# A delta-rule mixer inside a two-layer block: products between tokens by token instead of by place in a tile

**Profile.** How to read it: one execution, slowest core, us unless ns; L and a number is a source line. 1 busy time by engine, 2 the same in 40 slices (tenths; PEclk the granted TensorE clock), 3 DMA queues, 4 the chain that set the end, 5 groups by cost and what they waited for, 6 DMA issues and landing times.

```text
span 1472.2 us, 24848 instructions
## 1 busy us (share of the span) xinstructions
PE 1346.2 (91%) x10490; PEld 1134.3 (77%) x10490; DVE 903.6 (61%) x1192; ACT 613.0 (42%) x743; POOL 12.0 (1%) x18
## 2 busy tenths in 40 slices
PE   7999999999999997876779999999894859999998
PEld 6888888888888885765557777777653539999997
DVE  5666665665556556591458888888616386544444
ACT  4423333433323222430337777777402234555442
POOL 0000000000000000000000000000100000000000
PEclk9999999999999999796779999999997889999999
DMA  7101001300010031020039999999840124445452
GB/s 268 37 16 34 18 29 44 115 16 29 15 30 15 15 116 57 30 74 17 30 115 342 343 342 331 352 344 340 325 170 7 57 86 167 177 171 189 182 175 96
DMA packets 35471, 195.82 MB, mean 133 GB/s; under 512 B 3504, under 2 KB 3760, under 8 KB 15536
## 3 DMA queue, kind: packets, MB, share of 16 engines
q1 hardware_dynamic: 33040, 185.50, 34.8%
q0 software_dynamic: 2336, 8.91, 1.7%
HBM read 193.88 MB, written 0.52 MB: 132 GB/s over the span
## 4 chain that ended last, share of the span: by engine, by line
PE 84%; DVE 9%; issue 3%; ACT 2%; DMA 2%; POOL 0%; DVEq 0%; SPq 0%; POOLq 0%; ACTq 0%
PE psum L2047 13%; PE psum L450 12%; PE psum L398 12%; PE psum L1482 7%; PE psum L1502 4%; PE psum L1485 4%; PE psum L427 4%; PE psum L489 3%; PE psum L475 3%; PE psum L2029 3%; PE psum L1505 2%; PE psum L2060 1%; PE psum L1879 1%; PE psum L913 1%; PE psum L1514 1%
## 5 line engine op out<-in xcount | busy, mean ns | idle before, releaser
L398 PE MATMUL psum<-arena_r 128*128 128x512 f32 x768 | 241.4, 452 | 8.2 <-ACT arena_r L708 8.2
L1543 DVE TENSOR_TENSOR arena_r<-ring,arena_r 128x2048 fp32r<-128x2048 f32 x96 | 219.7, 2290 | 39.8 <-ACT arena_r L1537 39.6
L1537 ACT CAST arena_r<-ring 128x2048 fp32r<-128x2048 f32 x96 | 183.4, 1912 | 19.9 <-PE psum L1485 10.0
L450 PEld LDWEIGHTS psum<-ring_r,arena_r 128*128 128x128 f32 x1536 | 185.3, 192 | 6.5 <-issue 5.4
L450 PE MATMUL psum<-ring_r,arena_r 128*128 128x256 f32 x1536 | 188.7, 284 | 0.6 <-ACT ring L694 0.6
L2047 PE MATMUL psum<-arena_r 128*128 128x256 f32 x1536 | 184.5, 283 | 1.1 <-DVE arena_r L2106 1.1
L2047 PEld LDWEIGHTS psum<-arena_r 128*128 128x128 f32 x1536 | 184.4, 192 | 1.3 <-issue 1.3
L398 PEld LDWEIGHTS psum<-arena_r 128*128 128x128 f32 x768 | 141.2, 190 | 54.8 <-issue 8.7
L2002 DVE TENSOR_TENSOR arena_r<-ring,arena_r 128x2048 fp32r<-128x2048 f32 x44 | 100.9, 2292 | 117.0 <-ACT arena_r L1997 117.0
L427 PE MATMUL psum<-cst,arena 128*128 128x128 f32 x512 | 133.6, 271 | 0.5 <-DVE arena L590 0.5
L1482 PE MATMUL psum<-arena_r 128*128 128x512 f32 x512 | 132.4, 401 | 1.3 <-issue 1.3
(11 more groups left out here) (301 smaller groups left out, 1691.7 us busy)
## 6 DMA issues: line engine op xcount, KB each, us to landing
ring<-in_stream SPq DMA_DIRECT2D x151, 1024.0 KB, 4.9
arena<-in_ctxT POOLq DMA_DIRECT2D x8, 1024.0 KB, 11.2
arena<-in_ctxT SPq DMA_DIRECT2D x7, 1024.0 KB, 8.8
arena<-in_wk SPq DMA_DIRECT2D x16, 256.0 KB, 2.6
wv_in<-in_wv SPq DMA_DIRECT2D x8, 512.0 KB, 3.5
arena<-in_wq SPq DMA_DIRECT2D x16, 256.0 KB, 2.7
arena<-in_wo SPq DMA_DIRECT2D x2, 1024.0 KB, 6.1
row<-in_rows SPq DMA_DIRECT2D x1, 1320.0 KB, 14.5
```

The lines of the kernel that those rows point to most:

```text
L398: last = nc.tensor.matmul(bank, wk_sb[wp][:, c, :], cx[xp][kb][:, c, :], start=c == wp == xp == 0, stop=c == C - 1 and xp == 1)
L450: last = nc.tensor.matmul(bank[:, q * T:(q + 1) * T], cx[xp][kc // 4][:, c, kc % 4 * P:(kc % 4 + 1) * P], wv_sb[wp][:, c, :], start=c == w ...
L1537: nc.scalar.copy(mwhi[p % MB], ring[k % RING][:, :]).then_inc(moe_hi, 1)
L1543: nc.vector.tensor_tensor(mwlo[p % MB], ring[(BLK_MOE + p) % RING][:, :], mwhi[p % MB].bitcast(fp32), ALU.subtract).then_inc(moe_lo if p < ...
```

**Timings so far.**

| | before |
|---|---|
| time, median of 3 (range) | 1475.56 us (1468.86 to 1477.07) |
| profiled execution: its own time, span | 1474.05 us, 1472.2 us |
| busy: TensorE / VectorE / ScalarE | 91% / 61% / 42% |
| chain that ended last: TensorE / VectorE / issue | 84% / 9% / 3% |

**Reference program.**

```python
def _L0_attn_ref(x, Wq, Wk, Wv, Wo, Wg, Wgk, Wb, bb, A_log, conv_q_w, conv_k_w, conv_v_w, gnorm_w, dt_bias):
    ...
    q = jax.nn.silu(_causal_depthwise_conv(x @ Wq, conv_q_w))
    k = jax.nn.silu(_causal_depthwise_conv(x @ Wk, conv_k_w))
    v = jax.nn.silu(_causal_depthwise_conv(x @ Wv, conv_v_w))
    gk = -jnp.exp(A_log) * jax.nn.softplus(x @ Wgk + dt_bias)
    beta = jax.nn.sigmoid(x @ Wb + bb)
    ...
    q = _rope(_l2norm(q), DK // 2)
    k = _rope(_l2norm(k), DK // 2)

    def step(S, ins):
        q_t, k_t, v_t, g_t, b_t = ins
        S = S * jnp.exp(g_t)[..., None, None]
        pred = jnp.einsum('bhk,bhkv->bhv', k_t, S)
        delta = b_t[..., None] * (v_t - pred)
        S = S + k_t[..., None] * delta[..., None, :]
        o_t = jnp.einsum('bhk,bhkv->bhv', q_t, S)
        return (S, o_t)
    ...
    g = (x @ Wg).reshape(b, t, H, DV)
    o = o * jax.lax.rsqrt(jnp.mean(o * o, axis=-1, keepdims=True) + EPS)
    o = o * gnorm_w * jax.nn.silu(g)
    return o.reshape(b, t, H * DV) @ Wo
```

**Patch.** The diagonal blocks keep their layout. All products between tokens of different tiles are laid out by token: for each head one product of 128 by 128 tokens of keys with keys (`head_products`), and one of queries with keys, both batches in separate halves of PSUM. The decay table is one of 128 by 128 for each head: ScalarE multiplies the triangular constant by each head's decay (`gm`, 32 instructions), TensorE sums it and adds the mask, ScalarE takes the exponential. The query products are copied from PSUM by ScalarE (`qk`), and VectorE multiplies them by the table in four parts between the steps of the solve. `earlier` is one product over all earlier tokens, and the output is one product of 128 tokens for each head. The queries are projected, convolved and rotated ahead of the values.

```diff
-MIX_ORDER = (1, 2, 0, 3, 4)
+MIX_ORDER = (1, 0, 2, 3, 4)
...
-        def later_products(right):
...
+        def head_products(right, b):
+            for cc in range(C):
+                for i in range(4):
+                    r = tile_rows(i)
+                    last = nc.tensor.matmul(psum[:, 4 * b + i, cc * P:(cc + 1) * P], krot[r, cc, b, :], right[r, cc, b, :],
+                                            start=True, stop=True)
             return last
...
-            for g in range(G):
-                b, h = g % B, 4 * (g // B)
-                out = psum[:, g // 2, g % 2 * LATER:(g % 2 + 1) * LATER]
-                nc.tensor.matmul(out, later_g[:, b * H + h:b * H + h + 4, :], C_("own", LATER), start=True, stop=False)
-                last = nc.tensor.matmul(out, wide_g[:, b * H + h:b * H + h + 4, :], C_("between", LATER),
-                                        start=False, stop=True)
-                if g % 2:
-                    last.then_inc(deco_filled, 1)
-            turn_mix(pe, 2, 6)
-            pe.wait_ge(uc_ready, 1)
+            for n in range(G):
+                pe.wait_ge(gm_ready, n + 1)
+                if n >= 4:
+                    pe.wait_ge(dec_exp, n - 3)
+                nc.tensor.matmul(psum[:, n % 4, :], C_("gt"), four(gm, n), start=True, stop=False)
+                nc.tensor.matmul(psum[:, n % 4, :], ident_r, per_row(past_r, 4), start=False, stop=True).then_inc(dec_filled, 1)
+            turn_mix(pe, 1, 4)
+            pe.wait_ge(mix_evac, 3 * C)
             for cc in range(C):
                 for c in range(C):
                     project_mix(pe, 3, cc, c)
-            pe.wait_ge(deco_exp, 4)
-            later_products(krot).then_inc(kk_filled, 1)
+            pe.wait_ge(dec_exp, G)
+            head_products(krot, 0).then_inc(kk_filled, 1)
+            pe.wait_ge(mix_gs, 2)
+            pe.wait_ge(rope_ready, 2)
+            head_products(krot, 1).then_inc(kk_filled, 1)
+            for b in range(B):
+                pe.wait_ge(um_ready, b + 1)
+                head_products(qrot, b).then_inc(qk_filled, 1)
...
             def earlier(a, b):
...
-                        r = tile_rows(i)
-                        for n in range(a):
-                            o = LATER_AT[n] + (a - n - 1) * DK
-                            last = nc.tensor.matmul(psum[r, 6 + b, cc * DK:(cc + 1) * DK], umo[r, cc * B + b, o:o + DK],
-                                                    xw[r, cc, b, n, :], start=n == 0, stop=n == a - 1)
+                        h = 4 * cc + i
+                        last = nc.tensor.matmul(psum[tile_rows(i), 4 * b, cc * DK:(cc + 1) * DK], um[0:DK * a, b * H + h, tile_rows(a)],
+                                                xw[0:DK * a, b, h * DK:(h + 1) * DK], start=True, stop=True)
...
             def within(a, b):
...
-                        last = nc.tensor.matmul(psum[r, 6 + b, cc * DK:(cc + 1) * DK], xt[r, :, (cc * B + b) * NT + a],
+                        last = nc.tensor.matmul(psum[tile_rows(a), 4 * b + i, cc * DK:(cc + 1) * DK], xt[r, :, (cc * B + b) * NT + a],
                                                 rhs[r, b, cc, :] if a else vp[r, cc, b, 0, :], start=True, stop=True)
...
+            pe.wait_ge(xt_ready, 1)
+            for a in range(NT):
+                for b in range(B):
+                    if a:
+                        earlier(a, b)
+                    else:
+                        pe.wait_ge(qk_copied, 4 * b + 4)
+                        within(a, b)
+                for b in range(B):
+                    if a:
+                        within(a, b)
+            pe.wait_ge(sq_ready, 2)
+            for b in range(B):
+                pe.wait_ge(pm_ready, 2 * b + 2)
+                pe.wait_ge(x_ready, B * (NT - 1) + b + 1)
                 for cc in range(C):
                     for i in range(4):
+                        h = 4 * cc + i
+                        last = nc.tensor.matmul(psum[tile_rows(i), 4 * b, cc * P:(cc + 1) * P], xw[:, b, h * DK:(h + 1) * DK],
+                                                pm[:, b * H + h, :], start=True, stop=True)
+                last.then_inc(o_filled, 1)
...
         def mixer_act(act):
...
-            for cc in range(C):
-                evac_mix_act(act, 2, cc)
-            for k in range(4):
-                act.wait_ge(deco_filled, k + 1)
-                nc.scalar.activation(deco[:, 2 * k:2 * k + 2, :], psum[:, k, 0:2 * LATER].rearrange("p (g t) -> p g t", g=2),
-                                     ACT.Exp, scale=-1.0).then_inc(deco_exp, 1)
+            for h in range(BH):
+                ins = nc.scalar.activation(gm[:, h, :], C_("le"), ACT.Identity, scale=by_head(gdec[:, :, :])[:, h:h + 1])
+                if h % 4 == 3:
+                    ins.then_inc(gm_ready, 1)
+                if h % 8 == 7:
+                    evac_mix_act(act, 2, h // 8)
+            square_mix_act(act, 1, 1)
+            for n in range(G):
+                act.wait_ge(dec_filled, n + 1)
+                nc.scalar.activation(four(dec, n), bank4(n % 4), ACT.Exp, scale=-1.0).then_inc(dec_exp, 1)
             silu_mix_act(act, 2)
...
             for b in range(B):
+                act.wait_ge(qk_filled, b + 1)
+                heads = qk[:, b * H:(b + 1) * H, :].rearrange("p (c i) t -> p i c t", i=4)
+                for i in range(4):
+                    nc.scalar.copy(heads[:, i, :, :], bank4(4 * b + i)).then_inc(qk_copied, 1)
...
+        def um_dve(dve, b):
+            dve.wait_ge(kk_filled, b + 1)
+            rows = slice(0, P - DK)
+            products = psum[rows, 4 * b:4 * b + 4, :].rearrange("p i (c t) -> p i c t", c=C)[:, :, :, DK:]
+            o, d = [v[rows, b * H:(b + 1) * H, DK:].rearrange("p (c i) t -> p i c t", i=4) for v in (um, dec)]
+            nc.vector.tensor_tensor(o, products, d, ALU.mult).then_inc(um_ready, 1)
+
+        def pm_dve(dve, n):
+
+            heads = slice(n * H // 2, (n + 1) * H // 2)
+            dve.wait_ge(qk_copied, 4 * (n // 2) + 4)
+            nc.vector.tensor_tensor(pm[:, heads, :], qk[:, heads, :], dec[:, heads, :], ALU.mult).then_inc(pm_ready, 1)
...
         def solved_dve(dve, a, b):
-            dve.wait_ge(u_filled, B * a + b + 1)
-            scale = betap[:, :].rearrange("p (c b a) -> p c b a", c=C, b=B)[:, :, b, a]
-            nc.vector.tensor_tensor(xw[:, :, b, a, :], psum[:, 6 + b, 0:P].rearrange("p (c d) -> p c d", c=C),
-                                    per_elem(scale, DK), ALU.mult).then_inc(x_ready, 1)
+            dve.wait_ge(tile_filled, solved(a, b))
+            r = tile_rows(a)
+            heads = xw[r, b, :].rearrange("p (c i d) -> p i c d", i=4, d=DK)
+            scale = beta[r, b * H:(b + 1) * H].rearrange("p (c i) -> p i c", i=4).unsqueeze(3).to_broadcast([DK, 4, C, DK])
+            nc.vector.tensor_tensor(heads, psum[r, 4 * b:4 * b + 4, 0:P].rearrange("p i (c d) -> p i c d", c=C), scale,
+                                    ALU.mult).then_inc(x_ready, 1)
...
                 if r == 29 or r == 25:
                     conv_mix_dve(dve, 1, r == 25)
-                if r == 19:
+                if r == 20 or r == 17:
+                    conv_mix_dve(dve, 2, r == 17)
+                if r == 12:
+                    rope_start_dve(dve, 1, qrot)
+                if r == 10:
+                    rope_dve(dve, 1, qrot, 4)
+                if r == 6:
                     vp_dve(dve)
-                if r == 17 or r == 14:
-                    conv_mix_dve(dve, 2, r == 14)
-                if r == 10:
-                    rope_start_dve(dve, 2, qrot)
-                if r == 8:
-                    rope_dve(dve, 1, qrot, 6)
+                if r == 3:
+                    um_dve(dve, 0)
             nc.vector.transpose(xt.rearrange("p c n -> p (c n)"), xf.rearrange("p c j -> p (c j)")).then_inc(xt_ready, 1)
-            um_dve(dve)
+            um_dve(dve, 1)
             for a in range(NT):
                 for b in range(B):
                     if a:
                         rest_dve(dve, a, b)
-                if a == 1:
-                    dve.wait_ge(qk_filled, 1)
-                    nc.vector.tensor_tensor(pmd, psum[:, 4:6, :].rearrange("p k (n r) -> p (k n) r", r=DK), decd, ALU.mult).then_inc(pm_ready, 1)
+                if a:
+                    pm_dve(dve, a - 1)
                 for b in range(B):
                     solved_dve(dve, a, b)
-                if a == 1:
-                    dve.wait_ge(qk_filled, 2)
-                    later_dve(pmo).then_inc(pm_ready, 1)
+            pm_dve(dve, 3)
```

More of the change, by code:

```diff
@@ L57 @@
 NEXP = 3 * FQ
-CONST_NAMES = ["ident", "le", "gt", "past", "fold", "upto", "after", "own", "between", "ropec", "ropes",
+CONST_NAMES = ["ident", "le", "gt", "past", "fold", "upto", "after", "ropec", "ropes",
                "partner", "iota", "sums", "heads0", "heads1", "heads2", "heads3"]
-CONST_WIDTH = {"after": DK, "own": P + P // 2, "between": P + P // 2}
+CONST_WIDTH = {"after": DK}
```

(130 more changed lines are left out.)

13 lines of the change are left out of this document (1 added, 12 removed).

**Effect.** Run time went down by 1.2%.

The kernel after takes 1454.48 us (median of 4 runs, 1454.41 to 1457.2) against 1473.38 us before (4 runs): ratio 0.9878, 95% interval 0.9844 to 0.9911. It is faster by 18.9 us or 1.2%; the forecast was 1461 us with a range of 1450 to 1471. (The 1475.56 us ahead of the prediction are the median of the first three of these four runs before.)

The account below looks back on a forecast made before the run. VectorE was taken to bound the inverses, and the number of TensorE instructions the stage after them. About 29 us instead of 49 there saves 20 us, 6 us are given back earlier, net 14 us: 1461 us, range 1450 to 1471.

Parts of the forecast that it names:

- both mechanisms: Mixer: fewer TensorE instructions save 20 us after the inverses; added table and mask work gives 6 us back earlier.
- net gain of 14 us: Whole kernel: 20 us saved after the inverses, 6 us given back earlier, leading to 1461 us.
- a price for each matmul record, 31.5 ns: Stage after the inverses: 1568 TensorE records take 49.4 us, 31.5 ns each, so their number sets the stage.
- The rival: Solve, from the experiments: moving output products out of its way gains 6 us or more; no chance given.
- not 20: Stage after the inverses: about 29 us instead of 49, 20 us saved.
- the 17.6 us for the new stage's records: After the inverses: 560 TensorE records in place of 1568, at 31.5 ns each, take 17.6 us.
- The other terms: After the inverses, newly on the path: second mask multiply 1.75 us, four query copies 2.4 us, the steps another 7 us.
- not 6: Inverses: VectorE standing still about 4.5 us and a mask multiply of 1.75 us give back 6 us.
- The 32 multiplies of the decay table: ScalarE, ahead of the value evacuations: 32 multiplies of 128 elements at 0.28 us delay these by 9 us.
- VectorE's wait for the evacuations of the values: Inverses: VectorE stands still about 4.5 us because the value evacuations come later.
- the mask multiply that moved in: Inverses: one mask multiply of 1.75 us moves into this stage.
- The way to end slower: Mixer: four heads' products serialize, inverses end 12 us late, later stage gains only 4 us: 1484 us; slower 0.06.

**Why the prediction was right.**

The kernel became faster by 18.9 us (1473.38 to 1454.48 us), because the stage after the inverses, in which TensorE waited for its own instructions, has 557 TensorE records in place of 1572 and takes 23.5 us in place of 50.2. The forecast of 1461 us had the direction and both mechanisms right: fewer TensorE instructions shorten this stage, and the table's work lengthens the stage ahead of it, in which VectorE computes the inverses. Its net gain of 14 us is 5 us short, mainly because the stage after the inverses gained 6.7 us more than foreseen, while the inverses lost 1.5 us more.

- **The number of instructions sets the late stage: shown.** The prediction took TensorE's unexplained gaps (a third of the stage's chain of waits) as part of a price for each matmul record, 31.5 ns, without saying what they were. In the trace before, TensorE starts anew every 3.5 to 4.0 us, after 128 matmul records with their loads, whether those ran for 1.93 or for 3.74 us, and the instruction queue brings one packet of 16 KB, one for 256 instructions, in each such interval: it starts 1.0 to 1.6 us after one start of TensorE and 2.4 to 2.9 us ahead of the next, in all ten intervals. With the output products of three of four tiles left out of the kernel before (384 records) it was 12 us faster; with most query products left out as well (776 records in all) 23 us faster; the stage fell by 28.3 and 28.4 ns for each record. The work of the left-out products is only part of that: TensorE's busy time fell by 6.5 us where the stage fell by 10.9, and with both left out by 14.1 of 22.0. The rival, that these products merely stood in the way of the solve, falls: moved behind the solve with none left out, they gave a ratio of 0.9985 (0.9968 to 1.0002) and a stage 2.7 us shorter.

- **The late stage gained 26.7 us, not 20: the step that failed is the 17.6 us for the new stage's records.** The prediction multiplied 560 records, which was the right count, by 31.5 ns and put all of it on the path, as in a stage that lives on supply. The new stage does not: TensorE waits for VectorE and ScalarE between the steps, and packets arrive meanwhile (5 in 23.5 us). TensorE was busy for 16.2 us, not far from 17.6, but about 4 us of this ran beside VectorE and ScalarE; up to the last output product its part of the chain is 11.5 us. The other terms held: VectorE and ScalarE up to the last step take 10.5 us of the chain (1.65 us the mask multiply, 2.06 us the copies, 6.8 us the steps) against 11.2 foreseen (a mask multiply, four copies and four steps).

- **The inverses gave back 7.5 us, not 6.** The 32 multiplies of the decay table on ScalarE were put at 9 us and took 9.8; VectorE's wait for the evacuations of the values behind them was foreseen at 4.5 us and is 3.9 us; the mask multiply that moved in was foreseen at 1.75 us and is 1.75 us. Not foreseen was a wait of 2.0 us for the turned queries: TensorE's queue has that turn behind the table's sums, which wait for ScalarE's exponentials. With the evacuation of the values and the turn of the queries put ahead of the table, all work kept, the inverses took 43.8 us instead of 47.7, so 3.9 us of the loss are order and not work; the whole time moved too little (1452.49 against 1454.48 us, intervals that overlap) to be called a gain.

- **The tail of the mixer (norm, gate and output projection) is 1.4 us shorter**, which was not forecast: its granted clock was 1.00, where it was 0.88 before, and the 16 products of the output projection took 7.1 us there instead of 8.7.

- **The way to end slower (1484 us) did not come.** It had the products of four heads, which write the same columns, run one after another, and the inverses end 12 us late behind TensorE's queue. 64 of the new 32x128 key products took 2.07 us, 32 ns each, where 16 products on the full array with as many columns took 2.18 us on the chain, 136 ns each, both at a granted clock of 1.00: the four run side by side. The Trainium skill, "TensorEngine Tiling (Array Packing)", section "Key Properties", says that different tiles work in parallel; the trace agrees, with 32 against 136 ns, for tiles that lie in the same columns too. Of the late inverses 2.0 us came by TensorE's queue, the wait for the turn; VectorE waited for no key product.

What stays open is how the 26.7 us divide between instructions that are gone and the work that went with them; only the line of 28.4 ns for each record bears on it. With the output products of the kernel after cut into eight pieces of 16 columns each it became 13 to 14 us slower, the amount that instruction supply would give, but TensorE ran without a gap, at 42 ns for each piece where the granted clock was 0.50. That is a cost of each record on TensorE itself, and no proof of supply.

**What to carry to other kernels.**

Where a chain of small matmuls shows idle time that no wait explains, count the records between two such gaps and look at the instruction queue: here the gaps came after every 128 records whatever the products cost, the stage was paid by the instruction, and fewer, larger products won although they compute masked elements. Price the new version anew: here TensorE then waited for its neighbours, part of its records ran beside them, and the old price for each record put 17.6 us on the path where 11.5 were. Work that is moved ahead of the critical stage still has a place in the queues there; look at what stands behind it.

**What the runs showed of the hardware.**

- In the kernel before, TensorE's instructions came in packets of 16 KB, one in 3.5 to 4.0 us, while they were used up faster. A matmul record with its load then cost 27 to 31 ns, though 128 of 32x32 ran in 1.93 us (15 ns each) once they were there. In ten intervals a packet started 1.0 to 1.6 us after one start of TensorE and 2.4 to 2.9 us ahead of the next.
- The granted clock was 0.50 (1.2 GHz) throughout the new late stage, where TensorE was busy for 16.2 of 23.5 us, and 1.00 (2.4 GHz) in the tail behind it. The 16 products of the output projection took 7.1 us in that tail, and 8.8 us in the run with the values and the turn ahead of the table, whose tail had 0.89. Matmuls of 16 columns with their loads took 42 ns at 0.50, and 26 ns at 0.96 in the later of two stretches, behind one of 10.6 us in which TensorE was busy throughout.
- Four 32x128 products in the same columns ran side by side: 64 records in 2.07 us, against 16 records of 128x128 in 2.18 us, both at a granted clock of 1.00.
